# Attention with its softmax sums partly chained through accumulating DMAs, in a seven-bank ring

### What does this kernel compute?

```python
xn = layernorm(x)
q, k, v = xn @ Wq, xn @ Wk, xn @ Wv             # 16, 4 and 4 heads of 32
w = softmax(where(causal, q @ k.T / sqrt(32), -inf))
s = (w @ v) @ Wo
g = silu(xn @ W.T + b + top2_lora(xn))
return x + s * g
```

### What was edited?

Some steps (two of block 1, three of block 2, four of block 3; `CHAIN`) are no longer added by DVE or PE. The first of them stays in its `prob` buffer to the end of the unit, and the others are added to it by DMAs issued from GpSimd, one after the other. At the end of the unit PE sums this buffer and `acc` in one burst. No step is summed by PE by itself any more. The order of steps in a unit changes, there are seven `prob` buffers and three `q_stack` buffers (was six and four), sums take a bank of a ring of seven, y has one bank, which ScalarE copies out, and the batches of rounds start with one of a single round.

```diff
-        ring = [bank[i] for i in (4, 5, 0, 1, 2, 3)]
+        ring = [bank[i] for i in (4, 5, 0, 1, 2, 3, 7)]
         NRING = len(ring)
-        y_bank, sum_bank = [bank[6], bank[7]], [bank[7], bank[6]]
+        y_bank = bank[6]
...
-        NP_SLOT = 6
+        NP_SLOT, NQ = 7, 3
         k_stack = [sb(f"k_stack{s}", [KROWS, T], F32R, sbk) for s in range(2)]
-        q_stack = [sb(f"q_stack{j}", [KROWS, G, TB], F32R, sbk) for j in range(NB)]
+        q_stack = [sb(f"q_stack{n}", [KROWS, G, TB], F32R, sbk) for n in range(NQ)]
...
-            full, d = list(range(TT * j)), TT * j
-            if not j:
-                return list(range(TT))
-            return [0, d, 1, d + 1, 2, d + 2, d + 3] + full[3:]
+            d = TT * j
+            return [0, d, d + 1, d + 2, d + 3] + list(range(1, d)) if j else list(range(TT))
         BATCH = 2
-        EXTRA = (8,)
+        CHAIN = {1: (0, 5), 2: (0, 9, 3), 3: (0, 13, 3, 6)}
...
-        def sum_on_pe(k):
-            _, j, i = steps[k]
-            return diag(k) >= (1 if j else TT - 1) or (j == NB - 1 and i in EXTRA)
...
+        batches = [[0]]
+        for m in range(1, N_ROUNDS):
+            n = len(batches[-1])
+            if n == BATCH:
+                batches.append([m])
+            else:
+                batches[-1].append(m)
...
+        chains = {u: [step_of(u, i) for i in CHAIN[u % NB]] for u in range(KV * NB) if u % NB in CHAIN}
+        receivers = [ks[0] for ks in chains.values()]
+        merge_no = {}
+        for u in chains:
+            for k in sorted(chains[u][1:]):
+                merge_no[k] = len(merge_no) + 1
+        merges_to = {u: max(merge_no[k] for k in chains[u][1:]) for u in chains}
...
+            own = [k for k in range(NS) if unit(k) == u and k not in chains.get(u, ())]
+            if u % NB:
+                own.sort(key=lambda k: (diag(k) != 0, steps[k][2] != 1, k))
+            add_order.append(own)
...
+            ends = max(n for n in range(N_ROUNDS) if unit(rounds[n][0]) == unit(ks[0]))
+            free_at[s] = max([m + 4] + [ends + 3 for k in ks if k in receivers] + [m + 7 for k in ks if k in merge_no])
...
+        for b in range(len(batches) + 1):
+            if b < len(batches):
+                order_in_ring += [("event", e) for e in range(first_event[batches[b][0]],
+                                                              first_event[batches[b][-1] + 1])]
+            for n in batches[b - 1] if b else []:
+                if last_of_unit(rounds[n][-1]):
+                    order_in_ring.append(("unit", unit(rounds[n][-1])))
+        for n, use in enumerate(order_in_ring):
+            in_ring[use] = n % NRING
+            before_in_ring[use] = order_in_ring[n - NRING] if n >= NRING else None
...
+                    n = h * NB + j
+                    if n >= NQ:
+                        scored_to((n - NQ) // NB, (n - NQ) % NB)
+                    if h and j == 0:
+                        load_k(h, k_loaded[h % 2])
                     if h or j >= AHEAD:
                         load_q(h, j, q_loaded[j])
...
+            def merge(k):
+                u, no = unit(k), merge_no[k]
+                to, q0 = chains[u][0], first_q(k)
+                pool.wait_ge(S["exp_done"], events_to(k))
+                pool.wait_ge(S["pv_done"], round_of[to] + 1)
+                if diag(k) >= 0:
+                    pool.wait_ge(S["mask_done"], masks[k])
+                if no > 1:
+                    pool.wait_ge(S["merged"], 16 * (no - 1))
+                pool.dma_start(held(to)[0][:, :, q0:TB], held(k)[0][:, :, q0:TB], accum_op=ALU.add
+                               ).then_inc(S["merged"], 16)
...
+                if diag(k) == TT - 1:
+                    for n in range(k - TT + 1, k):
+                        if n in merge_no:
+                            merge(n)
+                elif diag(k) < 0 and k in merge_no:
+                    merge(k)
...
-            for e, (m, k, g0, g1) in enumerate(events):
-                if m >= NP_SLOT and e == first_event[m]:
-                    act.wait_ge(S["pv_done"], m - NP_SLOT + 1)
-                    freed = [n for n in rounds[m - NP_SLOT] if not sum_on_pe(n)]
-                    if freed:
-                        act.wait_ge(S["added"], adds[freed[-1]])
+            def evict(e):
+                m, k, g0, g1 = events[e]
+                if held_before[m] is not None and e == first_event[m]:
+                    act.wait_ge(S["pv_done"], held_before[m] + 1)
+                    for n in rounds[held_before[m]]:
+                        if n in receivers:
+                            act.wait_ge(S["sum_done"], unit(n) + 1)
+                        elif n in merge_no:
+                            act.wait_ge(S["merged"], 16 * merge_no[n])
+                        else:
+                            act.wait_ge(S["added"], adds[n])
...
+            def copy_y(u):
+                h, j = u // NB, u % NB
+                act.wait_ge(S["pv_done"], 1 + max(n for n in range(N_ROUNDS) if unit(rounds[n][0]) == u))
+                a(yT[:, h, j * TB:(j + 1) * TB], y_bank, ACT.Copy).then_inc(S["y_copied"], 1)
+            for b in range(len(batches) + 1):
+                if b < len(batches):
+                    for e in range(first_event[batches[b][0]], first_event[batches[b][-1] + 1]):
+                        evict(e)
+                for n in batches[b - 1] if b else []:
+                    if last_of_unit(rounds[n][-1]):
+                        copy_y(unit(rounds[n][-1]))
...
-                        pe.wait_ge(S["sums_taken"], u)
-                    if u == 0:
+                        pe.wait_ge(S["y_copied"], u)
+                    else:
                         pe.wait_ge(S["v_copied"], NT)
-                if sum_on_pe(k):
-                    if first_on_pe(k) and u:
-                        pe.wait_ge(S["y_made"], u)
-                    for g in range(G):
-                        mm_(sum_bank[u % 2][g * D:(g + 1) * D, q0:TB], ones32[:, :], p[:, g, c0:c0 + TB - q0],
-                            start=first_on_pe(k), stop=False, skip_group_check=True)
                 for g in range(G):
-                    last = mm_(y_bank[u % 2][g * D:(g + 1) * D, q0:TB], v_all[:, i, h * D:(h + 1) * D],
+                    last = mm_(y_bank[g * D:(g + 1) * D, q0:TB], v_all[:, i, h * D:(h + 1) * D],
                                p[:, g, c0:c0 + TB - q0], start=(i == 0), stop=last_of_unit(k))
                 if k == rounds[round_of[k]][-1]:
                     last.then_inc(S["pv_done"], 1)
@@ -739,17 +823,24 @@
             def end_sums(k):
                 u = unit(k)
-                pe.wait_ge(S["added"], adds[k])
+                ring_free("unit", u)
+                if u in chains:
+                    pe.wait_ge(S["merged"], 16 * merges_to[u])
+                    for g in range(G):
+                        mm_(sum_bank(u)[g * D:(g + 1) * D, :], ones32[:, :], held(chains[u][0])[0][:, g, :],
+                            start=True, stop=False, skip_group_check=True)
+                pe.wait_ge(S["added"], adds[add_order[u][-1]])
                 for g in range(G):
-                    last = mm_(sum_bank[u % 2][g * D:(g + 1) * D, :], ones32[:, :], acc[u % 2][:, g, :],
-                               start=False, stop=True, skip_group_check=True)
+                    last = mm_(sum_bank(u)[g * D:(g + 1) * D, :], ones32[:, :], acc[u % 2][:, g, :],
+                               start=u not in chains, stop=True, skip_group_check=True)
                 last.then_inc(S["sum_done"], 1)
...
-            def normalise(k):
-                h, j, _ = steps[k]
-                u = unit(k)
+            def normalise(u):
+                h, j = u // NB, u % NB
                 dve.wait_ge(S["sum_done"], u + 1)
-                v.transpose(sumT[:, :, :].rearrange("p b d -> p (b d)"), sum_bank[u % 2]).then_inc(S["sums_taken"], 1)
+                v.transpose(sumT[:, :, :].rearrange("p b d -> p (b d)"), sum_bank(u)).then_inc(S["sums_taken"], 1)
                 dve.wait_ge(S["sums_taken"], u + 1)
                 v.reciprocal(recT[:, :, :], sumT[:, :, 0:1]).then_inc(S["rec_made"], 1)
                 dve.wait_ge(S["rec_made"], u + 1)
                 v.transpose(rec[:, :, :], recT[:, :, :].broadcast_to((P, TB // D, D))).then_inc(S["rec_spread"], 1)
                 dve.wait_ge(S["rec_spread"], u + 1)
-                v.tensor_tensor(yT[:, h, j * TB:(j + 1) * TB], y_bank[u % 2],
-                                rec[:, :, :].rearrange("p b d -> p (b d)"), ALU.mult).then_inc(S["y_made"], 1)
-            for k in range(NS):
-                add_up(k)
-                if last_of_unit(k):
-                    normalise(k)
+                dve.wait_ge(S["y_copied"], u + 1)
+                y = yT[:, h, j * TB:(j + 1) * TB]
+                v.tensor_tensor(y, y, rec[:, :, :].rearrange("p b d -> p (b d)"), ALU.mult
+                                ).then_inc(S["y_made"], 1)
```

(100 more changed lines are left out.)

1 line of the change is left out of this document (added).

### What does the profiler show before the change?

How to read it: one execution, slowest core, us unless ns; L and a number is a source line. 1 busy time by engine, 2 the same in 40 slices (tenths; PEclk the granted TensorE clock), 3 DMA queues, 4 the chain that set the end, 5 groups by cost and what they waited for, 6 DMA issues and landing times.

```text
span 532.4 us, 8732 instructions
## 1 busy us (share of the span) xinstructions
PE 512.0 (96%) x3326; PEld 314.6 (59%) x3326; DVE 382.4 (72%) x452; ACT 345.1 (65%) x694; POOL 116.4 (22%) x100
## 2 busy tenths in 40 slices
PE   6999999999998999999999999999999999998997
PEld 6788888888883453544453544453544453536885
DVE  6476274364253888997788997788997788996554
ACT  3432332423307889897888897888997888995330
POOL 1560000020002330302330302330302330317440
PEclk9899999999999999999999999999999999998999
DMA  7890320601797202016302015202010000022552
GB/s 219 317 332 4 131 68 0 196 1 51 201 214 157 63 2 60 1 35 147 62 1 62 1 38 145 62 1 61 1 47 16 1 1 1 1 87 97 179 172 99
DMA packets 23578, 44.38 MB, mean 83 GB/s; under 512 B 2768, under 2 KB 3792, under 8 KB 23120
## 3 DMA queue, kind: packets, MB, share of 16 engines
q1 hardware_dynamic: 23536, 43.82, 29.4%
HBM read 28.87 MB, written 14.94 MB: 82 GB/s over the span
## 4 chain that ended last, share of the span: by engine, by line
PE 87%; DVE 6%; ACT 3%; DMA 1%; issue 1%; SPq 0%; DVEq 0%; ACTq 0%
PE banks L710 26%; PE banks L734 22%; PE banks L617 11%; PE banks L634 10%; PE banks L767 9%; PE banks L731 4%; ACT prob L560 3%; PE banks L744 3%; PE banks L587 2%; DVE acc L1001 2%; DMA g_all<-in_wq 1%; DVE sumT L1009 1%; PE banks L603 1%; DVE stats L810 0%; DVE meanvar L817 0%
## 5 line engine op out<-in xcount | busy, mean ns | idle before, releaser
L560 ACT ACTIVATE prob<-banks 128x512 f32<-128x512 f32 (+1 forms) x560 | 274.7, 618 | 47.8 <-PE banks L710 45.8
L1001 DVE TENSOR_TENSOR acc<-acc,prob 128x2048 f32<-128x2048 f32 (+1 forms) x84 | 198.0, 2357 | 14.1 <-ACT prob L560 5.7
L710 PE MATMUL banks<-q_stack,k_stack 98*128 98x512 f32 (+1 forms) x560 | 154.5, 412 | 0.2
L710 PEld LDWEIGHTS banks<-q_stack,k_stack 98*128 98x128 f32 x560 | 99.1, 187 | 86.7 <-ACT prob L560 58.0
L734 PE MATMUL banks<-prob,v_all 128*32 128x512 f32 (+3 forms) x1280 | 137.1, 533 | 7.4 <-DVE sumT L1009 7.4
L477 POOL TENSOR_SCALAR_AFFINE_SELECT prob<-prob 128x512 f32<-128x512 f32 x64 | 69.7, 1101 | 277.7 <-ACT prob L560 277.7
L734 PEld LDWEIGHTS banks<-prob,v_all 128*32 128x32 f32 x1280 | 35.1, 109 | 64.0 <-issue 32.4
L1001 DVE TENSOR_TENSOR acc<-prob 128x2048 f32<-128x2048 f32 (+1 forms) x16 | 34.4, 2148 | 4.3 <-ACT prob L560 4.3
L1009 DVE STREAM_TRANSPOSE sumT<-banks 128x512 f32<-128x512 f32 x16 | 11.5, 717 | 30.7 <-PE banks L744 30.7
L731 PE MATMUL banks<-prob,ones 128*32 128x128 f32 (+3 forms) x352 | 28.4, 394 | 0.0
L634 PE MATMUL banks<-wT_h,xT_h 128*128 128x512 f32 x64 | 25.8, 404 | 0.0
(11 more groups left out here) (140 smaller groups left out, 590.0 us busy)
## 6 DMA issues: line engine op xcount, KB each, us to landing
q_stack<-q_scr SPq DMA_DIRECT2D x48, 256.0 KB
x_re<-in_x SPq DMA_DIRECT2D x4, 1024.0 KB, 6.0
out<-o_st SPq DMA_DIRECT2D x16, 256.0 KB, 2.0
x_all<-in_x SPq DMA_DIRECT2D x3, 1024.0 KB, 14.9
k_stack<-k_scr SPq DMA_DIRECT2D x12, 256.0 KB, 6.9
x_all<-in_x SPq DMA_DIRECT2D x4, 256.0 KB, 3.5
g_all<-in_wq SPq DMA_DIRECT2D x1, 1024.0 KB, 7.7
g_all<-in_wT SPq DMA_DIRECT2D x1, 1024.0 KB, 13.1
```

What stands on the lines that cost most here:

```text
L560: a(p[:, g0:g1, c0:c0 + TB - first_q(k)], score_out(e), ACT.Exp, scale=SCALE).then_inc(S["exp_done"], 1)
L710: last = mm_(score_out(e), k_stack[h % 2][:, i * P:(i + 1) * P], q_stack[j][:, g0:g1, first_q(k):TB], start=True, stop=True)
L1001: v.tensor_tensor(to[:, :, q0:TB], before[:, :, q0:TB], p[:, :, c0:c0 + TB - q0], ALU.add).then_inc(S["added"], 1)
```

### What were the times without the change?

| | before |
|---|---|
| median time | 536.8 us (three runs, 536.75 to 536.99) |
| the profiled execution's own time | 534.11 us |
| its span in the profile | 532.4 us |
| PE busy | 512.0 us (96%) |
| DVE busy | 382.4 us (72%) |
| ACT busy | 345.1 us (65%) |
| POOL busy | 116.4 us (22%) |
| chain that ended last, PE's share | 87% |
| granted TensorE clock | 0.994 of full speed |

### What was expected?

PE was taken to bound the attention, busy 71.1 of 73 us in one head's stretch. 536.8 - 8.8 - 3.7 = 524.3 us, plus 2 us for DVE ending late and PE waiting: 526.3 us, between 519 and 545.

### Faster or slower?

The kernel now needs 1.0% less time.

The changed kernel takes 529.8 us (median of four runs, 529.55 to 532.12) against 536.8 us for the kernel before: 0.990 of it, interval 0.987 to 0.993 (the two medians alone give 0.987, the edge of it). The profiled execution took 529.84 us with a span of 528.1 us, 4.3 us under the span before; the rest of the 7.0 us between the medians lies within the scatter from run to run (the kernel before ranged from 532.8 to 537.9 us in all its runs here).

What follows compares the result with a forecast made beforehand.

Steps and rivals of the forecast that it cites:

- PE's sums: On PE, 44 single sums (21.3 us) go and 12 bursts of 1.04 us (12.5 us) come: 8.8 us less.
- Half of a 7.4 us wait given back: PE's products with v no longer wait 7.4 us for DVE; copying the single y bank returns half: 3.7 us less.
- VectorE late and PE waiting: DVE takes each unit's late diagonal steps and may end a short unit late; with PE waiting, 2 us more.
- The transfers: 24 accumulating transfers: at 6.0 us per MB, block 3's three, chained, need under 18 of some 31 us; nobody waits.
- waits at 9 us each: If accumulating transfers take 9 us each, PE's waits would be small and the time about 535 us.
- The feared 12 us: Accumulates take 12 us: PE waits about 10 us per block 3 unit, 5 in block 2; about 585 us.

### Why the kernel got faster, and where the prediction held

Some words first. The attention runs in units, one for each key head and block of 512 queries; block 0 has 4 steps of 128 keys, block 3 has 16. `acc` is the buffer in which VectorE (DVE) adds the exponentials of many steps, and at the end of a unit TensorE (PE) sums it with a burst of eight matmuls. A single sum is one step summed by PE directly.

The main cause is that the change relieves PE and DVE at once. In the kernel before PE was busy 31.16 of the 32.12 us of a block 3, and DVE, close behind, 28.44. Leaving out PE's 44 single sums alone gave a median of 538.6 us against 535.1 us for the kernel before beside it (534.9 us over the five shortest of its ten runs); leaving out 12 of DVE's 2.3 us adds alone gave 536.1 against 535.4 us; leaving out both gave 519.5 us. The change does both: it takes out the single sums, adds a second burst in 12 of the 16 units, and takes work off DVE, 25.1 us of its busy time (382.4 to 357.3), as 24 transfers take over additions. Of the 16 us that the pair is worth it kept 7.0 us by the medians (4.3 us by the profiled executions). Most of the rest is measured: the changed kernel without DVE's late diagonal adds and without the transfers took 519.9 us. The new order of the steps, the seventh `prob` buffer, the three `q_stack` buffers and the first batch of one round were not run by themselves.

The forecast was 10.5 us less (526.3 us), and 7.0 us less was measured (529.8 us), inside its range of 519 to 545 us. Its likeliest outcome, faster with a chance of 0.68, came, but the gain was 1.0% (1.3% by the medians) where 2.0% was forecast; with a line drawn at 2% that is no change, to which it gave 0.06. That the time came out so near is in part luck, because several terms missed and offset each other.

- **PE's sums, forecast 8.8 us less** (44 single sums of 21.3 us out, 12 bursts of 1.04 us in). With the ring held at six banks PE was busy 505.9 us, 6.1 us less than the 512.0 us before: the right size, a little less. The bursts came in as forecast (12.5 us in that run). The 21.3 us were the sums' share of the chain; leaving the single sums out of the kernel before took 15.7 us off PE's busy time. The reason given was incomplete. That PE bounds the attention was read from its busy share (71.1 of 73 us) and taken to mean that PE's time comes off the end; with the single sums alone taken out it did not, since PE then waited 8.0 us for masks and 7.2 us for `acc`. With DVE relieved as well the waits for masks were gone.
- **Half of a 7.4 us wait given back, forecast 3.7 us less.** The wait for DVE to read the sums went, and the copy of y by ScalarE cost PE 1.4 us. So 6.0 us less, better than forecast, but partly because PE was waiting for DVE at that time anyway: with DVE's late adds left out the copy cost PE 4.3 us, which would make the forecast's 3.7 us nearly right.
- **Not foreseen: the seventh bank.** It took a further 7.7 us off PE's busy time (505.9 to 498.2), since with six banks the eighth score of a batch waited for its own batch's second exponential (two rounds took 4.04 us against 3.90). It was worth only 0.7 us of time, 530.5 against 529.8 us, which is not clear of noise.
- **VectorE late and PE waiting, forecast 2 us: the step that failed.** The change gives DVE a last diagonal add in each block, two in blocks 1 to 3, and DVE can't begin a unit's adds before step 1, which now comes after all the diagonal steps (DVE idle 37.4 us for it, where its first adds waited 4.3 us before). PE's wait for `acc` rose from 3.4 to 11.1 us. With these late adds left out the kernel took 521.3 us, so they cost 8.5 us: block 0 fell from 8.93 to 7.89 us and block 1 from 15.36 to 14.20 us in two of four heads. In a block 1 of the changed kernel DVE's first add, of two full steps, takes 2.29 us, and adds of 1.2, 0.7 and twice 2.3 us, 6.84 us in all, follow it in one line to the end of the unit.
- **The transfers, forecast 6 us each and no wait.** They took 7.8 us (1 MB) and 7.2 us (768 KB) in the median, 6.6 to 9.3 us in all. PE waited 5.3 us for them, 4.5 us of it in three of the block 3 units, whose three transfers follow one another, and 0.7 us in a block 1. The forecast called waits at 9 us each small and put the time at about 535 us. By its own start at 8 us into a unit of 31 us, three transfers fit only up to 7.7 us each, and at 9 us PE would wait 4 us in each block 3, at 12 us 13 us and not 10. In the trace the three start earlier, 5.2 us into a block 3, and end 29.3 us into its 30.2 us; the earlier start covered most of the longer transfers. Without the transfers the kernel took 527.2 us, 2.6 us less (1.2 us by the profiled spans), because part of the wait hid DVE's: PE's wait for `acc` grew from 11.1 to 15.1 us. The feared 12 us did not come up here, but it is near: with step 1 moved two rounds forward, and the first transfer issued some 2 to 4 us later in its unit, one took 13.6 us beside k and q loads and the kernel 571.4 us.

In PE's time of the profiled executions the misses are these: 7.7 us more waiting for `acc` against an allowance of 2 us, and 5.3 us for the DMAs against none, partly made up by the seventh bank and the cheaper copy of y. DVE's lateness is the largest of them, so the 3.5 us by which the forecast was too low lie with it first.

The wait for masks in the run without single sums is told by the trace first: GpSimd's masks take 0.63 us at best, and two of them 5.30 us where DVE adds from two SBUF operands all the while. The Trainium skill, "SBUF — State Buffer", section "Who interferes with whom", says that a DVE instruction with two SBUF inputs contends with a GpSimd instruction that reads SBUF. The trace agrees. In the changed kernel DVE waits for step 1 while the first masks of a unit run (in one block 2, three masks in a row took 2.20 us), and the mean of all masks falls from 1101 to 917 ns.

### What carries over to other kernels?

Where a second engine runs at almost 90% of the bounding one, test the two reliefs as a two by two table before believing in either: here each read as worthless and the pair was worth 3%. Count for each stretch, also the shortest, the serial line of the engine that must finish last before the closing operation: in the changed kernel 29 us of VectorE's small last adds cost 8.5 us of time, while in the kernel before 27 us of its adds in the middle of units cost nothing. A chain of DMAs that ends just in time is a cliff: know what else the queues carry at the moment when each is issued.

### What did the runs show of the hardware that was not expected?

An accumulating transfer of 1 MB between SBUF buffers took 7.8 us in the median, where a plain load of 1 MB from HBM took 6.1 us; it is not twice as slow. The Trainium skill, "DMA: Bandwidth & Descriptors", section "Anatomy of one DMA — SWDGE (gpsimd) path", fits a transfer issued from GpSimd as 2.0 us plus its bytes at 436 GB/s, which would make 4.4 us of 1 MB, an estimate; the accumulating ones here lie well above it, so the measurement decides. Issuing one took GpSimd 0.85 us for rows of 8 KB and 1.28 us for the 768 KB in rows of 1.5 KB. Beside 1.5 MB of k and q loads one of 768 KB took 13.6 us, where the same transfer, issued 2.7 us ahead of its loads instead of 1.1, took 7.8.

In that run with step 1 moved forward PE waited 7.2 us for this transfer. The granted clock was 0.50 of full speed (1.2 of 2.4 GHz) after it, and a burst of 1.06 us took 1.94 us; over that whole execution it was 0.961, against 0.993 in the changed kernel.
